# One ScalarE Silu for the feed-forward activation, a longer ring for its result, and new orders on five engines

## The diff under test

The Identity and Tanh passes on ScalarE and the product on VectorE are replaced by one ScalarE `Silu` from PSUM with bias b1; the steps that round hT and make hT_lo are kept. `half_z` is gone, its halved bias too, and the ring of `hT` has six buffers. The order lists of all engines and the PSUM banks are new. Longer lists are cut in the diff.

```diff
 SYNC_ORDER = """
-    adj.0:0 wo.0:1 xT.1:0 wo.0:2 rows.0:0 heads.0:0-1 ident.0:0 xT.2:0 wo.0:0 w1.0:2 w2.0:1 w1.0:1 heads.1:0-1 w1.0:0
-    adj.1:0 x1.0:0 ctx.0:0-1 xT.3:0 w2.0:2 w2.0:0 rows.0:1 ctx.0:2-3 x_gamma2.0:0 adj.2:0 heads.2:0-1 ctx.1:0-1 x1.1:0
...
+    ident.0:0 wo.0:1 xT.1:0 adj.0:0 rows.0:0 heads.0:0-1 xT.2:0 w1.0:2 wo.0:0 xT.3:0 x1.0:0 heads.1:0-1 adj.1:0 wo.0:2
+    w2.0:1 ctx.0:0-1 w2.0:0 rows.0:1 ctx.0:2-3 w2.0:2 w1.0:0-1 ctx.1:0-1 heads.2:0-1 adj.2:0 x1.1:0 ctx.1:2-3 cross.2:0
...
 """
 TENSOR_ORDER = """
-    v.0:0-1@0,1 qk.1:0@2 scores.0:0-1@3,4,5,6 qk.1:1-5@7,0,2,3,4 probsT.0:0@7,0 qk.2:0-3@2,3,1,5 context.0:0@4
-    scores.1:0@7,6 qk.2:4@0 probsT.0:1@4,2 v.1:0-1@3,1 qk.2:5@5 v.2:0-1@7,6 context.0:1@0 probsT.1:0@2,5
-    attention_out.0:0@4 scores.1:1@3,1 context.1:0@2 qk.3:0-2@5,0,3 attention_out.0:1@1 qk.3:3-5@5,0,3 probsT.1:1@4,1
...
+    v.0:0-1@6,7 qk.1:0-1@0,1 scores.0:0-1@2,3,4,5 qk.1:2-5@6,7,0,2 qk.2:0@3 probsT.0:0@1,6 qk.2:1-3@7,0,2 context.0:0@3
+    scores.1:0-1@1,4,5,7 probsT.0:1@6,0 v.1:0@3 qk.2:4-5@2,1 attention_out.0:0@4 context.0:1@6 probsT.1:0@0,2 v.1:1@1
+    v.2:0-1@3,6 attention_out.0:1@0 context.1:0@2 qk.3:0-5@5,7,1,4,2,0 x1T.0:0@5 probsT.1:1@7,1 x1T.0:1@4 v.3:0@2
...
 """
 SCALAR_ORDER = """
-    qk.0:0-5 qk.1:0 w_hi.0:1-2 exp.0:0-3 qk.1:1-4 w_hi.0:5 qk.1:5 probsT.0:0 exp.0:4-7 ctxT_hi.0:0 w_hi.0:4 qk.2:0-3
-    w_hi.0:3 qk.2:4 exp.1:0-2 qk.2:5 exp.1:3 probsT.0:1 probsT.1:0 ctxT_hi.0:1 w_hi.0:6 w_hi.0:8 exp.1:4-6 qk.3:0-2
-    ctxT_hi.1:0 exp.1:7 squares1.0:0-1 qk.3:3-5 probsT.1:1 x1T_hi.0:0-1 exp.2:0-3 ctxT_hi.1:1 silu.0:0-6 exp.2:4-5
-    silu.0:7-8 exp.2:6-7 squares1.1:0-1 silu.0:9-10 ctxT_hi.2:0 silu.0:11 exp.3:0 x1T_hi.1:0-1 exp.3:1-3 silu.1:0-1
-    squares2.0:0 silu.1:2-3 squares2.0:1 ctxT_hi.2:1 silu.1:4-11 squares1.2:0 ctxT_hi.3:0 exp.3:4-7 squares1.2:1
-    x1T_hi.2:0 squares2.1:0 x1T_hi.2:1 squares2.1:1 silu.2:0-2 ctxT_hi.3:1 silu.2:3-9 squares1.3:0 silu.2:10-11
-    squares1.3:1 squares2.2:0 x1T_hi.3:0-1 squares2.2:1 silu.3:0-11 last_hi.3:1 table.3:0
-    squares2.3:0 root3.3:0 squares2.3:1 root3.3:1
+    qk.0:0-5 qk.1:0 exp.0:0-3 qk.1:1-5 qk.2:0 probsT.0:0 w_hi.0:1 qk.2:1 exp.0:4-7 qk.2:2 ctxT_hi.0:0 w_hi.0:2 qk.2:3
+    w_hi.0:5 probsT.0:1 exp.1:0-3 qk.2:4-5 ctxT_hi.0:1 w_hi.0:6 probsT.1:0 exp.1:4-7 ctxT_hi.1:0 w_hi.0:8
+    squares1.0:0-1 qk.3:0-1 w_hi.0:3 qk.3:2-4 x1T_hi.0:0 qk.3:5 probsT.1:1 w_hi.0:4 x1T_hi.0:1 ctxT_hi.1:1 exp.2:0-3
+    silu.0:0-3 squares1.1:0 silu.0:4-6 squares1.1:1 silu.0:7-11 exp.2:4-6 ctxT_hi.2:0 exp.2:7 x1T_hi.1:0-1
+    squares2.0:0-1 silu.1:0-2 exp.3:0-3 silu.1:3-7 squares1.2:0 ctxT_hi.2:1 silu.1:8-11 squares1.2:1 exp.3:4-5
+    x1T_hi.2:0-1 squares2.1:0 ctxT_hi.3:0 exp.3:6-7 silu.2:0-2 squares2.1:1 silu.2:3-9 ctxT_hi.3:1 silu.2:10-11
+    squares1.3:0-1 x1T_hi.3:0-1 silu.3:0-1 squares2.2:0-1 silu.3:2-11 table.3:0 last_hi.3:1 squares2.3:0 root3.3:0
+    squares2.3:1 root3.3:1
 """
 VECTOR_ORDER = """
-    xT_split.1:0 v.0:0 add_adj.0:0 max.0:0 add_adj.0:1 max.0:1 xT_split.2:0 norm.0:0-1 v.0:1 w_lo.0:2 add_adj.0:2
-    max.0:2 w_hi.0:0 add_adj.0:3 probsT.0:0 max.0:3 norm.0:2 w_lo.0:5 ctxT_lo.0:0 norm.0:3 w_lo.0:4 add_adj.1:0-1
...
+    xT_split.1:0 v.0:0-1 add_adj.0:0-1 max.0:0-1 xT_split.2:0 norm.0:0-1 add_adj.0:2 w_hi.0:0 add_adj.0:3 max.0:2
+    probsT.0:0 max.0:3 norm.0:2-3 ctxT_lo.0:0 w_lo.0:2 add_adj.1:0-1 max.1:0-1 probsT.0:1 w_lo.0:5 norm.1:0-1 v.1:0
...
 """
 GPSIMD_ORDER = """
-    w_lo.0:1 w_lo.0:0 add_bo.0:0 w_lo.0:7 rstd1.0:0-1 x1_b2.0:0-1 add_gamma2.0:0 add_bo.1:0 hidden_lo.0:0-7
-    hidden_lo.0:11 rstd1.1:0-1 hidden_lo.1:0-1 rstd2.0:0 hidden_lo.1:2 rstd2.0:1 hidden_lo.1:3 x1_b2.1:0-1 rstd3.0:0-1
...
+    w_lo.0:0-1 add_bo.0:0 w_lo.0:7 rstd1.0:0-1 x1_b2.0:0-1 add_bo.1:0 hidden_lo.0:0-1 rstd1.1:0 hidden_lo.0:2-4
+    rstd1.1:1 hidden_lo.0:5-7 hidden_lo.0:11 add_gamma2.0:0 rstd2.0:0-1 x1_b2.1:0-1 hidden_lo.1:0 rstd3.0:0
...
 """
@@ -118,7 +112,7 @@
     QK = 2 * KD
     F2_PARTS = KF // 2
     HALF = HEADS // 2
-    RING = 3
+    RING = 6
     PAIRS = KD
     BANKS = 8
     QUARTERS = 4
@@ -144,7 +138,7 @@
         w_hi = sb("w_hi", [P, UNITS, UNIT], F32R)
         w_lo = sb("w_lo", [P, UNITS, UNIT], F32R)
         cols = sb("cols", [P, at])
-        cols_scaled = sb("cols_scaled", [P, KD + KF])
+        cols_scaled = sb("cols_scaled", [P, KD])
         neg_max = sb("neg_max", [P, HEADS])
         rows = sb("rows", [P, len(ROW_NAMES), D])
         ident = sb("ident", [P, P])
@@ -155,7 +149,6 @@
             pass
         hT_hi = sb("hT_hi", [P, KF, NT], F32R)
         hT_lo = sb("hT_lo", [P, KF, NT], F32R)
-        half_z = sb("half_z", [P, RING, NT])
         hT = sb("hT", [P, RING, NT])
         x1_b2 = sb("x1_b2", [P, TILES, D])
         y2 = sb("y2", [P, TILES, D + 1])
@@ -239,8 +232,7 @@
         ctxT_hi_done = signal("ctxT_hi_done", TILES)
         squares1_done = signal("squares1_done", TILES)
         x1T_hi_done = signal("x1T_hi_done", TILES)
-        half_z_done = signal("half_z_done", KF)
-        tanh_done = signal("tanh_done", KF)
+        hT_done = signal("hT_done", KF)
         squares2_done = signal("squares2_done", TILES)
 
 
@@ -259,7 +251,6 @@
         x1_scaled = signal("x1_scaled", TILES)
         x1_done = signal("x1_done", TILES)
         x1T_split = signal("x1T_split", TILES)
-        hT_done = signal("hT_done", KF)
         hT_hi_done = signal("hT_hi_done", KF)
         hT_lo_by_dve = signal("hT_lo_by_dve", KF - len(LO_ON_POOL))
         y2_done = signal("y2_done", TILES)
@@ -531,7 +522,7 @@
                     "context": lambda: (ctxT_lo_done.sem, ctxT_lo_done.at(g, n + 1)),
                     "attention_out": lambda: (squares1_done.sem, squares1_done.at(g, n + 1)),
                     "x1T": lambda: (x1T_split.sem, x1T_split.at(g, n + 1)),
-                    "up": lambda: (half_z_done.sem, half_z_done.at(g, n + 1)),
+                    "up": lambda: (hT_done.sem, hT_done.at(g, n + 1)),
                     "down": lambda: (squares2_done.sem, squares2_done.at(g, n + 1)),
                 }[kind]()
 
@@ -780,7 +771,7 @@
                     act.wait_ge(v_done.sem, v_done.at(1, TILES))
                 nc.scalar.copy(x1T_hi[:, :, tokens(t)], bank("x1T", g, t)[:, 0:D].rearrange("p (c n) -> p c n", c=KD)).then_inc(x1T_hi_done.sem, 1)
 
-            def silu_parts(g, f):
+            def silu(g, f):
 
                 act.wait_ge(up_done.sem, up_done.at(g, f + 1))
 
@@ -789,10 +780,8 @@
                 elif g > 0:
                     act.wait_ge(*hT_lo_done(g - 1, KF - RING + f))
                 nc.scalar.activation(
-                    half_z[:, f % RING, :], bank("up", g, f)[:, 0:NT], ACT.Identity, bias=cols_scaled[:, KD + f : KD + f + 1], scale=0.5
-                ).then_inc(half_z_done.sem, 1)
-                act.wait_ge(half_z_done.sem, half_z_done.at(g, f + 1))
-                nc.scalar.activation(hT[:, f % RING, :], half_z[:, f % RING, :], ACT.Tanh).then_inc(tanh_done.sem, 1)
+                    hT[:, f % RING, :], bank("up", g, f)[:, 0:NT], ACT.Silu, bias=col("b1", f)
+                ).then_inc(hT_done.sem, 1)
 
             def last_residual_hi(g, t):
 
@@ -850,7 +839,7 @@
 
             steps = {
                 "w_hi": split_next_hi, "qk": evacuate_qk, "exp": exponentials, "probsT": evacuate_probsT,
-                "ctxT_hi": context_hi, "squares1": squares1, "x1T_hi": x1T_high, "silu": silu_parts, "squares2": squares2, "root3": last_root3,
+                "ctxT_hi": context_hi, "squares1": squares1, "x1T_hi": x1T_high, "silu": silu, "squares2": squares2, "root3": last_root3,
                 "last_hi": last_residual_hi, "table": load_root_table,
             }
             for name, g, n, _ in in_order(SCALAR_ORDER):
@@ -893,8 +882,7 @@
                 nc.vector.memset(last_eps[:, 1:2], LN_EPS)
                 nc.vector.memset(x1[:, :, D:], (D * RMS_EPS) ** 0.5)
                 dve.wait_ge(cols_in.sem, 16)
-                nc.vector.tensor_scalar(cols_scaled[:, 0:KD], cols[:, 0:KD], SCALE, None, ALU.mult)
-                nc.vector.tensor_scalar(cols_scaled[:, KD:], cols[:, col_at["b1"] : col_at["b1"] + KF], 0.5, None, ALU.mult).then_inc(consts_ready.sem, 1)
+                nc.vector.tensor_scalar(cols_scaled[:, :], cols[:, 0:KD], SCALE, None, ALU.mult).then_inc(consts_ready.sem, 1)
 
             def evacuate_v(g, t):
 
@@ -988,13 +976,6 @@
                     x1T_lo[:, :, tokens(t)], bank("x1T", g, t)[:, 0:D].rearrange("p (c n) -> p c n", c=KD),
                     plain(x1T_hi[:, :, tokens(t)]), ALU.subtract,
                 ).then_inc(x1T_split.sem, 1)
-
-            def hidden(g, f):
-
-                dve.wait_ge(tanh_done.sem, tanh_done.at(g, f + 1))
-                nc.vector.scalar_tensor_tensor(
-                    hT[:, f % RING, :], hT[:, f % RING, :], 1.0, half_z[:, f % RING, :], ALU.add, ALU.mult
-                ).then_inc(hT_done.sem, 1)
 
             def hidden_high(g, f):
                 if g > 0 and f == 0:
@@ -1082,7 +1063,7 @@
```

(52 more changed lines are left out.)

## The computation

```python
scores = jnp.einsum('bhqd,bhkd->bhqk', q, k) * scaling + adj[:, None]
attn = jax.nn.softmax(scores, axis=-1)
x1 = rmsnorm(x + ctx @ wo + bo, alpha1, gamma1)
ff = jax.nn.silu(x1 @ w1 + b1) @ w2 + b2
x2 = rmsnorm(x1 + ff, alpha2, gamma2)
return layernorm(x + x2)
```

## The kernel as it stood

| what | value |
|---|---|
| median of 3 runs | 195.1 us (194.38 to 195.27) |
| profiled execution, span of its slowest core (7) | 193.0 us |
| spans of the 8 cores | 190.6 to 193.0 us |
| mean granted TensorE clock, per core | 0.989 to 0.995 |
| TensorE busy | 182.6 us (95%) |
| VectorE busy | 152.4 us (79%) |
| ScalarE busy | 110.5 us (57%) |
| GpSimd busy | 71.4 us (37%) |
| chain of waits: TensorE, DMA, ScalarE, VectorE | 81%, 10%, 3%, 2% |

### Profiler output for the unedited kernel

How to read it: one execution, slowest core, us unless ns; L and a number is a source line. 1 busy time by engine, 2 the same in 40 slices (tenths; PEclk the granted TensorE clock), 3 DMA queues, 4 the chain that set the end, 5 groups by cost and what they waited for, 6 DMA issues and landing times.

```text
span 193.0 us, 3909 instructions; the slowest of 8 cores (190.6 to 193.0 us)
## 1 busy us (share of the span) xinstructions
PE 182.6 (95%) x1418; PEld 176.8 (92%) x1418; DVE 152.4 (79%) x325; ACT 110.5 (57%) x323; POOL 71.4 (37%) x80
## 2 busy tenths in 40 slices
PE   7789899999999999999999999999999999999970
PEld 6688799899899999989999999999999999999960
DVE  1285589998999897996789999898577895688744
ACT  3254489982894867980576576436447325665520
POOL 2000202030705555513008962343874562574600
PEclk9999999999999999999999999999999999999996
DMA  5877699879350323006002320234203200200211
GB/s 92 225 212 218 124 279 312 264 184 320 138 149 23 111 54 90 2 15 145 0 2 56 82 80 0 59 128 109 84 3 102 82 5 0 82 3 0 82 41 41
DMA packets 12147, 19.27 MB, mean 100 GB/s; under 512 B 1504, under 2 KB 9952, under 8 KB 12128
## 3 DMA queue, kind: packets, MB, share of 16 engines
q1 hardware_dynamic: 12128, 19.02, 35.7%
HBM read 13.77 MB, written 1.57 MB: 80 GB/s over the span
## 4 chain that ended last, share of the span: by engine, by line
PE 81%; DMA 10%; SPq 3%; ACT 3%; DVE 2%; issue 1%
PE psum L515 69%; DMA stage<-w_in 4%; DMA xT<-xT_in 4%; PE psum L638 4%; PE psum L612 3%; DMA qkT_last<-qkT 2%; PE psum L564 2%; PE psum L661 1%; PE psum L622 1%; SPq L431 1%; ACT qkT L737 1%; ACT w_hi L719 1%; DVE y L1044 0%; ACT y L828 0%; DVE bn L1048 0%
## 5 line engine op out<-in xcount | busy, mean ns | idle before, releaser
L515 PE MATMUL psum<-x1T_hi,w_hi 128*128 128x256 f32 x162 | 45.5, 281 | 0.0
L515 PE MATMUL psum<-x1T_hi,w_lo 128*128 128x256 f32 x162 | 45.3, 280 | 0.0
L515 PE MATMUL psum<-x1T_lo,w_hi 128*128 128x256 f32 x162 | 45.2, 279 | 0.0
L1130 POOL TENSOR_TENSOR hT_lo<-hT,hT_hi 128x256 fp32r<-128x256 f32 x36 | 28.9, 815 | 41.4 <-DVE hT_hi L1003 41.3
L791 ACT ACTIVATE half_z<-psum,cols_scaled 128x256 f32<-128x256 f32 x48 | 22.5, 470 | 18.3 <-POOL hT_lo L1130 10.9
L515 PE MATMUL psum<-w_hi,hT_hi 128*128 128x384 f32 x96 | 32.9, 342 | 0.0
L515 PE MATMUL psum<-w_hi,hT_lo 128*128 128x384 f32 x96 | 32.3, 336 | 0.0
L515 PE MATMUL psum<-w_lo,hT_hi 128*128 128x384 f32 x96 | 32.2, 336 | 0.0
L995 DVE SCALAR_TENSOR_TENSOR hT<-hT,half_z 128x256 f32<-128x256 f32 x48 | 24.4, 525 | 9.9 <-ACT hT L795 9.7
L743 ACT ACTIVATE probs<-probs,neg_max 128x128 f32<-128x128 f32 x64 | 24.9, 392 | 11.5 <-DVE neg_max L933 11.5
L515 PEld LDWEIGHTS psum<-x1T_hi,w_hi 128*128 128x128 f32 x162 | 30.4, 187 | 0.4 <-issue 0.2
(11 more groups left out here) (113 smaller groups left out, 385.7 us busy)
## 6 DMA issues: line engine op xcount, KB each, us to landing
stage<-w_in SPq DMA_DIRECT2D x6, 768.0 KB, 9.2
probsT<-probs SPq DMA_DIRECT2D x16, 128.0 KB, 2.7
stage<-watt_in SPq DMA_DIRECT2D x8, 192.0 KB, 5.9
x<-x_in SPq DMA_DIRECT2D x4, 384.0 KB, 4.2
x_gamma<-x_in SPq DMA_DIRECT2D x4, 384.0 KB, 3.5
out<-y SPq DMA_DIRECT2D x8, 192.0 KB, 1.9
xT<-xT_in SPq DMA_DIRECT2D x3, 384.0 KB, 5.4
rows<-rows_in SPq DMA_DIRECT2D x1, 960.0 KB, 12.4
```

Source lines behind the costliest of these rows:

```text
L515: done = nc.tensor.matmul(out, left[a](step), right[b](step), start=first and n == 0 and m == 0, stop=last and n == len(steps) - 1 and m == 2,
L1130: nc.gpsimd.tensor_tensor(hT_lo[:, f, :], hT[:, f % RING, :], plain(hT_hi[:, f, :]), ALU.subtract).then_inc(hT_lo_by_pool.sem, 1)
```

## Measured

Run time went up by 1.4%.

| what | before | after |
|---|---|---|
| median of 4 runs each | 195.19 us | 197.95 us (197.02 to 198.89) |
| ratio to before, 95% interval | | 1.0145 (1.0113 to 1.0177) |
| profiled execution, slowest core | 193.0 us | 196.8 us |
| spans of the 8 cores | 190.6 to 193.0 us | 190.9 to 196.8 us |
| VectorE, ScalarE busy | 152.4, 110.5 us | 140.2, 100.4 us |

The kernel became slower, by 1.45%. The fastest core is where it was (190.9 us, before 190.6 us); five of the others are 2.6 to 5.9 us behind it, and which ones differs from run to run.

What follows compares the result with a forecast made beforehand. The prediction took TensorE to bound the kernel from 40 to 180 us, with ScalarE and VectorE savings worth 0 us. Only the front moved the sum: 195.1 - 0.8 = 194.3 us, range 192.2 to 197.3 us.

Steps and rivals of the forecast that it cites:

- TensorE bounds the kernel from 40 to 180 us: Middle of the kernel: 139.99 us of matmuls in 140 us at full clock; the diff can only open gaps.
- The tail: After the last matmul: stays as it is.
- A Silu that costs what the Identity pass did: On ScalarE: the Silu should cost about what the Identity pass from PSUM costs.
- seven table loads of 1.283 us: On ScalarE before the square root: Silu and Exp probably need different tables, adding 9.0 us of loads.
- all off the path: ScalarE and VectorE changes from 40 to 180 us: they do not shorten the TensorE-bound stretch, 0 us.
- VectorE loses the 24.4 us of its products: On VectorE: the change removes 48 products, 24.4 us, so the engine comes out relieved.
- ScalarE waits less for GpSimd: On ScalarE: six buffers for hT in place of three shorten its waits for GpSimd; no size given.
- The new orders give 0.8 us in the front: First 40 us: one more projection of group 1 ahead of the scores fills most of a wait; counted -0.8 us.
- the wait of 0.8 us for the moved heads: In the front: the last scores wait 0.8 us for their moved heads, which the new order should mostly fill.
- the sum: Whole kernel: 195.1 - 0.8 = 194.3 us, with only the front moving.
- The strongest way to the other side: Two or three gaps from table loads, or weights held back in the front: about 197 us; no separate chance.

## Looking back

### Why the prediction was wrong

**The cause.** The time went up because of the new orders, in the stretch ahead of the first Silu. With Tanh in the place of Silu, which needs no table load beside Exp, the kernel on the new orders still took 1.0138 of the time before, against 1.0145 with Silu. By the medians more than half of it is one wait: ScalarE's list has the rounding of the third piece of w2 (a weight of the feed-forward part) ahead of the squares of the first norm, and the piece is loaded so late that it lands at about 55 us on slow cores. The squares free a PSUM bank for TensorE, whose weight loads waited up to 3.0 us for it; on core 7 it then needed about 1.5 us more for its matmuls at 1.2 GHz. With that rounding moved behind the squares the ratio was 1.0061 (1.0013 to 1.0108).

**TensorE bounds the kernel from 40 to 180 us, and the diff can only open gaps there.** Right. The gap is 2.75 us between 40 and 60 us on the slowest core; from 60 to 180 us there is none. The tail stayed as forecast too: from the last matmul to the end of the span core 7 took 6.2 us before and after.

**A Silu that costs what the Identity pass did, seven table loads of 1.283 us, and all off the path.** Right for this kernel: 473 against 470 ns for a pass, seven loads, 8.9 us, none with a gap of TensorE behind it. It was right only because of the new orders. The same Silu on the old orders, with nine loads, took 1.0264 of the time before, and with Tanh there 1.0025. The prediction had the loads as a danger, but did not see that the change was a trade: orders that bear table loads, with a front that is tighter against DMAs. The Trainium skill ("ScalarE: Activation LUTs", section "What ACT_TABLE_LOAD costs") gives 1283 ns for a load and 1380 ns of drain, 2.66 us for each switch. The load was 1.283 us here; the drain does not show: on core 7 the operation ahead of a load ended at 72.63 us, the load ran from 72.65 to 73.93 us, and a Silu began at 73.94 us. The measurement decides, and the prediction's 9.0 us stand.

**VectorE loses the 24.4 us of its products, and ScalarE waits less for GpSimd.** VectorE's busy time fell by 12.2 us only: the product went, but the rounding to hT_hi took 24.6 us in place of 13.9 us. It cost no time, since TensorE had no gap where it runs. ScalarE's wait for hT_lo fell from 10.9 to 0.6 us, as forecast.

**The new orders give 0.8 us in the front, and nothing anywhere else.** This is the step that failed, in two ways. The gain was read from core 7 alone, which was the worst core of the kernel before: its idle time in the first 40 us did fall, from 4.17 to 2.34 us, and the wait of 0.8 us for the moved heads was gone. Over the eight cores the mean went from 2.58 to 2.52 us, so nothing was won; core 1 went from 1.71 to 3.35 us. And the sum stopped at 40 us: it put the effect of the orders behind that at nothing, while the new load order issued three pieces of weights from 46 us on and left the use of one where a late landing stops TensorE. The stretch from 40 to 60 us cost up to 2.9 us of idle time, 1.38 us in the mean over the cores against 0.05 us before.

**The strongest way to the other side: table loads that open gaps, or a load order that holds back weights, at about 197 us.** The second of the two is what happened, at 46 us and so behind the front as the sum had cut it, with 197.95 us, above the range that ended at 197.3 us. All ways of becoming slower by over 0.5% together had a chance of 0.23, which was too small for a reason that the diff showed: in the load list the last piece of w2 and two of w1 had moved behind the second moves of context, which wait for VectorE.

**What stays open.** The remaining 0.6% was not isolated. With the rounding moved, the weight loads waited 1.5 us on core 3 and 1.3 us on core 7 for the moved context rows, for which no core waited before. On core 7 TensorE came for them 3.6 us after the first move went out, before 3.8 us; the last move landed 3.9 us after its issue, before 2.5 us. These waits can be a part of it only: TensorE's idle time up to 180 us was 2.7 us in the mean over the cores, before 2.6 us, while the spans were 0.9 us longer in the mean. Where the rest lies is open.

### What to carry to other kernels

In a kernel whose engines follow fixed lists, a step that waits for a DMA stands in front of all that is listed behind it: put it behind the steps that free something for the bounding engine, and judge its place by the slowest landing of any core, not by the median. Moving the load forward instead can hurt a small transfer on the critical path, as it did here (1.0267 against 1.0061 for moving its use). A function that needs another table than its neighbours was free in one order of the list and cost 2.4% in another (1.0264 with it, 1.0025 without), where the list crossed between them just ahead of what the bounding engine waited for; so test function and order apart.

### What the runs showed of the hardware

The same 768 KB load, issued within 0.6 us on two cores of one execution, landed after 5.0 us on one and 8.8 us on the other. By their spans, the slow cores were others in other executions.

On core 7 of the changed kernel, rounding a 128x256 tile from SBUF to SBUF on VectorE took 250 ns at best and 1,900 ns at worst. The worst one ran beside a GpSimd addition (start, length):

```profile
74.99 1.85 POOL L1085 TENSOR_TENSOR x<-x,rows 128x768 f32<-128x768 f32 x1 [4.62 <-DMA x<-x_in]
...
75.08 1.90 DVE L984 CAST hT_hi<-hT 128x256 fp32r<-128x256 f32 x1
```

It ended 0.14 us after the addition. The Trainium skill ("SBUF — State Buffer", section "SBUF: two separate sides") says that GpSimd shares a pair of ports with VectorE where VectorE runs in a two-port mode or reads two inputs from SBUF, and that whichever starts first holds the pair for its whole instruction and blocks the other; this pair of rows fits that.

Over the eight cores, the casts with no GpSimd operation beside them took 285 ns in the mean before the change and 284 ns after it, and none over 296 ns. Those that overlapped one took 419 ns in the mean before (166 of 384 casts) and 672 ns after (256 of 384), some of them no longer than alone. So the growth of the mean, on core 7 from 318 to 547 ns, lies wholly in casts that ran beside GpSimd; why such a meeting costs more in the changed kernel was not tried.
